# Maxima score products on 64 rows of the array, between the two halves of a transposed product of the other 64 rows

## The edit

`q_stack` loses its copy for each head: the queries of two heads lie in one stack, as the keys do, with no zeros, and are written by one copy of 128 rows in place of two of 64. Both kinds of score product contract over the 64 rows of their head. A `score_ahead` unit is issued 15 steps ahead, not 14, between the two transposed products of `s2`; 15 is odd, so that it is of the other head, in the other 64 rows. The first 15 units of a layer are still issued alone. The zeroing of `q_stack` on GpSimd goes.

```diff
@@ -47,7 +47,8 @@
 PER_PAIR = 4
 PER_GROUP = 2 * GROUP
 NS = 2 * GROUPS * PER_GROUP
-AHEAD = 14
+
+AHEAD = 15
 BLOCKS = NS // GROUP
 MX_RING = 2
 W_RING = 3
@@ -90,7 +91,7 @@
              ("ada_load", 0, 1), ("ada_load", 0, 2), ("b2_load",)]
     steps += [("stats", 0, 0, 0), ("stats", 0, 0, 1), ("aggr", 0, 0, 0), ("sel_set",), ("ln", 0, 0, 0), ("tr", 0, 0, 0),
               ("w_split", 0, W_QKV0), ("w_split", 0, W_QKV1), ("w_split", 0, W_QKV_TAIL)]
-    steps += [("stats", 0, 0, 2), ("stats", 0, 0, 3), ("aggr", 0, 0, 1), ("q_zero",), ("ada_row", 0, 0), ("ada_t", 0, 0),
+    steps += [("stats", 0, 0, 2), ("stats", 0, 0, 3), ("aggr", 0, 0, 1), ("ada_row", 0, 0), ("ada_t", 0, 0),
               ("ln", 0, 0, 1), ("mod", 0, 0, 0), ("split", 0, 0, 0)]
     steps += [("w_load", 0, c) for c in FIRST_LOADS]
     steps += heads_steps(0)
@@ -301,7 +302,7 @@
         w_fc1 = sb("w_fc1", (P, 5, FF), F32R)
         w_fc2 = sb("w_fc2", (P, 2, FT, C), F32R)
         w_stage = sb("w_stage", (P, W_RING, FF))
-        q_stack = sb("q_stack", (P, 2, HP, HALF), F32R)
+        q_stack = sb("q_stack", (P, HP, HALF), F32R)
         k_stack = sb("k_stack", (P, HP, TOK), F32R)
         qk_hi = sb("qk_hi", (P, QK_RING, 2, HALF), F32R)
         qk_lo = sb("qk_lo", (P, QK_RING, 2, HALF), F32R)
@@ -351,7 +352,7 @@
         bank_done, bank_free = sems("bank_done", NBANK), sems("bank_free", NBANK)
 
         const_in, cond_in, x_in_sem, ln_in = sem("const_in"), sem("cond_in"), sems("x_in", 2), sem("ln_in")
-        zeroed, v_ones, sel_step, sel_set, qk_ones, q_zeroed = sem("zeroed"), sem("v_ones"), sem("sel_step"), sem("sel_set"), sem("qk_ones"), sem("q_zeroed")
+        zeroed, v_ones, sel_step, sel_set, qk_ones = sem("zeroed"), sem("v_ones"), sem("sel_step"), sem("sel_set"), sem("qk_ones")
         cond_exp, cond_step, ada_in, b2_in = sem("cond_exp"), sem("cond_step"), sems("ada_in", 3), sem("b2_in")
         ada_step, gate_ready = sem("ada_step"), sem("gate_ready")
         w_in, w_gated, w_high, w_low = sems("w_in", W_RING), sem("w_gated"), sem("w_high"), sem("w_low")
@@ -563,7 +564,7 @@
                     taken_out(sp, "mx", layer, g)
                     for j in range(GROUP):
                         pp, i = divmod(j, 2)
-                        sp.dma_start(q_stack[SIDE * i + KS:SIDE * i + KM, i, p + pp, :].bitcast(F32),
+                        sp.dma_start(q_stack[SIDE * i + KS:SIDE * i + KM, p + pp, :].bitcast(F32),
                                      mx_rows[j:j + 1, r, :, :].bitcast(F32)).then_inc(mx_in[2 * r + pp], 16)
                 elif kind == "x2" and args[0] == LAYERS - 1:
                     tt = args[1]
@@ -607,6 +608,17 @@
                 for i in range(HT):
                     last = tr(ps[0:3 * TAIL, P * i:P * (i + 1)], src[:, i, 2 * P:CREP], ident[:, :])
                 last.then_inc(done, 1)
+
+            def score_ahead(layer, s):
+
+                h, p, qt, i = s // 32, s // 4 % HP, s // 2 % 2, s % 2
+                if s % PER_PAIR == 0:
+                    taken_out(pe, "sel", layer, 0, stack_of(1, p))
+                    taken_out(pe, "sel", layer, 1, stack_of(1, p))
+                    taken_out(pe, "sel", layer, h, stack_of(0, p))
+                ps, done = bank_to_fill(pe, "s1", layer, s)
+                rows, q0 = slice(SIDE * i, SIDE * (i + 1)), P * qt
+                mm(ps[:, :], q_stack[rows, p, q0:q0 + P], k_stack[rows, p, :], start=True, stop=True).then_inc(done, 1)
 
             pe.wait_ge(const_in, 16)
             for step in STEPS:
@@ -676,16 +688,8 @@
                                    Weights(w_qkv, slice(2 * C, 3 * C))).then_inc(done, 1)
                 elif kind == "s1":
                     layer, s = args
-                    h, p, qt, i = s // 32, s // 4 % HP, s // 2 % 2, s % 2
-                    if s % PER_PAIR == 0:
-                        taken_out(pe, "sel", layer, 0, stack_of(1, p))
-                        taken_out(pe, "sel", layer, 1, stack_of(1, p))
-                        taken_out(pe, "sel", layer, h, stack_of(0, p))
-                        if s == 0 and layer == 0:
-                            pe.wait_ge(q_zeroed, 2)
-                    ps, done = bank_to_fill(pe, *step)
-                    q0 = P * qt
-                    mm(ps[:, :], q_stack[:, i, p, q0:q0 + P], k_stack[:, p, :], start=True, stop=True).then_inc(done, 1)
+                    if s < AHEAD:
+                        score_ahead(layer, s)
                 elif kind == "mx":
                     layer, g = args
                     taken_out(pe, "s1", layer, PER_GROUP * g + PER_GROUP - 1)
@@ -701,10 +705,13 @@
                         G = group_no(layer, t // PER_GROUP)
                         pe.wait_ge(mx_in[2 * (G % MX_RING) + p % 2], 32 * (G // MX_RING + 1))
                     ps, done = bank_to_fill(pe, *step)
+                    rows = slice(SIDE * i, SIDE * (i + 1))
                     for a in range(2):
                         kt = 2 * kk + a
-                        last = mm(ps[:, HALF * a:HALF * (a + 1)], k_stack[:, p, P * kt:P * (kt + 1)],
-                                  q_stack[:, i, p, :], start=True, stop=True)
+                        last = mm(ps[:, HALF * a:HALF * (a + 1)], k_stack[rows, p, P * kt:P * (kt + 1)],
+                                  q_stack[rows, p, :], start=True, stop=True)
+                        if a == 0 and t + AHEAD < NS:
+                            score_ahead(layer, t + AHEAD)
                     last.then_inc(done, 1)
                 elif kind == "pv":
                     layer, n, a = args
@@ -841,13 +848,8 @@
                     q_over(act, layer, h, which, p)
                     ps, free = bank_filled(act, *step)
                     both_sides = ps[:, :].rearrange("p (b n) -> p b n", b=2)
-                    if which:
-                        fn(k_stack[:, p:p + 2, HALF * h:HALF * (h + 1)], both_sides, ACT.Copy).then_inc(free, 1)
-                    else:
-                        for i in range(2):
-                            rows = slice(SIDE * i, SIDE * (i + 1))
-                            last = fn(q_stack[rows, i, p:p + 2, :], both_sides[rows, :, :], ACT.Copy)
-                        last.then_inc(free, 1)
+                    dst = k_stack[:, p:p + 2, HALF * h:HALF * (h + 1)] if which else q_stack[:, p:p + 2, :]
+                    fn(dst, both_sides, ACT.Copy).then_inc(free, 1)
                 elif kind == "v_out":
                     layer, tt = args
                     if tt == 0:
@@ -1039,13 +1041,8 @@
                     q_over(dve, layer, h, which, p)
                     ps, free = bank_filled(dve, *step)
                     both_sides = ps[:, :].rearrange("p (b n) -> p b n", b=2)
-                    if which:
-                        v.tensor_copy(k_stack[:, p:p + 2, HALF * h:HALF * (h + 1)], both_sides).then_inc(free, 1)
-                    else:
-                        for i in range(2):
-                            rows = slice(SIDE * i, SIDE * (i + 1))
-                            last = v.tensor_copy(q_stack[rows, i, p:p + 2, :], both_sides[rows, :, :])
-                        last.then_inc(free, 1)
+                    dst = k_stack[:, p:p + 2, HALF * h:HALF * (h + 1)] if which else q_stack[:, p:p + 2, :]
+                    v.tensor_copy(dst, both_sides).then_inc(free, 1)
                 elif kind == "s1":
                     layer, s = args
                     g, pp, qt, i = s // PER_GROUP, s // PER_PAIR % 2, s // 2 % 2, s % 2
@@ -1131,12 +1128,6 @@
                                                  ident_pairs)
                     g.tensor_copy(sel[:, 1, 0, :, :].rearrange("p l (i c) -> p l i c", c=SIDE)[:, :, :, KS:KM],
                                   ident[:, None, None, P - 1:P].to_broadcast([P, 3, 2, 2])).then_inc(sel_set, 1)
-                elif kind == "q_zero":
-                    pool.wait_ge(sel_set, 1)
-                    pool.wait_ge(rstd_done[0], 2)
-                    for i in range(2):
-                        g.memset(q_stack[SIDE * (1 - i):SIDE * (2 - i), i, :, :].bitcast(F32), 0.0).then_inc(q_zeroed, 1)
-                        pool.wait_ge(q_zeroed, i + 1)
                 elif kind == "w_split" and args[1] in TAILS:
                     if args != (0, W_QKV_TAIL):
                         main, tail = split_counts(*args)

```

## The computation

```python
ada = silu(c) @ W_ada + b_ada
shift_msa, scale_msa, gate_msa, shift_mlp, scale_mlp, gate_mlp = split(ada, 6)
h = layernorm(x) * (1 + scale_msa) + shift_msa
q, k, v = h @ W_qkv + b_qkv            # 16 heads of 18
attn = softmax(q @ k.T * 18 ** -0.5)   # 512 x 512 for each head
x = x + gate_msa * ((attn @ v) @ W_proj + b_proj)
h = layernorm(x) * (1 + scale_mlp) + shift_mlp
x = x + gate_mlp * (gelu(h @ W_fc1 + b_fc1) @ W_fc2 + b_fc2)
```

## The kernel as it stood

| | before |
|---|---|
| time, median of 3 runs | 333.75 us |
| time of the profiled execution | 333.18 us |
| its span, slowest of 8 cores | 331.4 us |
| TensorE products busy | 272.7 us (82%) |
| TensorE weight loads busy | 200.1 us (60%) |
| VectorE busy | 191.1 us (58%) |
| ScalarE busy | 146.7 us (44%) |
| GpSimd busy | 106.4 us (32%) |
| mean granted TensorE clock, 8 cores | 0.962 to 1.000 |

### Its profile

The page is one execution under the profiler, slowest core; times in us unless marked ns, Lnnn a source line. Parts: engine busy times, 40 slices in busy tenths (PEclk is TensorE's granted clock), DMA queues, the critical chain, the costliest instruction groups (busy, mean ns, idle before and its releaser), DMA issues.

```text
span 331.4 us, 5584 instructions; the slowest of 8 cores (327.1 to 331.4 us)
## 1 busy us (share of the span) xinstructions
PE 272.7 (82%) x2003; PEld 200.1 (60%) x2003; DVE 191.1 (58%) x399; ACT 146.7 (44%) x287; POOL 106.4 (32%) x85
## 2 busy tenths in 40 slices
PE   0608989989798898796799798889999988985896
PEld 0208846844444465385689797675555554775896
DVE  5292654776854976402855635876868865207431
ACT  1213531466355564745224045276666646635130
POOL 4750007548942900200412000849950002003120
PEclk9999995899999999999999989999999999999999
DMA  5962011225242013000000000044000000000011
GB/s 115 295 140 74 3 21 59 74 63 148 91 137 73 25 38 88 1 2 1 2 0 2 0 0 1 2 127 145 21 1 4 1 4 1 2 0 0 2 36 38
DMA packets 11594, 15.20 MB, mean 46 GB/s; under 512 B 3168, under 2 KB 8772, under 8 KB 11568
## 3 DMA queue, kind: packets, MB, share of 16 engines
q1 hardware_dynamic: 11568, 14.85, 16.2%
HBM read 14.12 MB, written 0.59 MB: 44 GB/s over the span
## 4 chain that ended last, share of the span: by engine, by line
PE 48%; issue 15%; DVE 14%; POOL 10%; ACT 6%; DMA 3%; SPq 3%; POOLq 0%; ACTq 0%; DVEq 0%
PE ps L582 15%; PE ps L770 7%; PE ps L706 5%; PE ps L724 4%; PE ps L688 4%; POOL w_fc L1189 3%; DVE mx L1056 3%; PE ps L667 2%; PE ps L583 2%; DMA w_stage<-L_cond_b_qkv 2%; POOL w_stage L1184 2%; PE ps L625 2%; PE ps L668 2%; SPq L535 1%; ACT uf L914 1%
## 5 line engine op out<-in xcount | busy, mean ns | idle before, releaser
L1056 DVE TENSOR_REDUCE mx<-ps 128x1 f32<-128x512 f32 x128 | 84.8, 684 | 39.3 <-PE ps L688 38.4
L880 ACT ACTIVATE probs<-ps 128x512 f32<-128x512 f32 x128 | 73.3, 591 | 54.0 <-PE ps L706 52.0
L706 PE MATMUL ps<-q_stack,k_stack 128*128 128x256 f32 x256 | 58.4, 312 | 4.9 <-ACT probs L880 4.3
L688 PE MATMUL ps<-k_stack,q_stack 128*128 128x512 f32 x128 | 53.5, 429 | 5.7 <-DVE mx L1056 4.2
L706 PEld LDWEIGHTS ps<-q_stack,k_stack 128*128 128x128 f32 x256 | 40.1, 189 | 27.2 <-issue 13.3
L724 PE MATMUL ps<-probs,v_sb 128*32 128x256 f32 x512 | 40.5, 391 | 1.6 <-ACT probs L880 1.6
L770 PE MATMUL ps<-w_fc,hid 128*128 128x288 f32 x216 | 31.1, 299 | 4.0 <-DVE hid L1113 2.3
L582 PE MATMUL ps<-hpost,w_fc 128*128 128x256 f32 x216 | 31.5, 286 | 1.6 <-DVE hpost L1024 1.6
L770 PEld LDWEIGHTS ps<-w_fc,hid 128*128 128x128 f32 x216 | 29.1, 188 | 5.3 <-POOL hid L1207 2.2
L688 PEld LDWEIGHTS ps<-k_stack,q_stack 128*128 128x128 f32 x128 | 24.7, 195 | 11.6 <-DVE mx L1056 5.5
L582 PEld LDWEIGHTS ps<-hpost,w_fc 128*128 128x128 f32 x216 | 28.3, 191 | 3.8 <-DVE hpost L1024 2.1
(11 more groups left out here) (136 smaller groups left out, 420.2 us busy)
## 6 DMA issues: line engine op xcount, KB each, us to landing
w_stage<-L_cond_W_fc SPq DMA_DIRECT2D x4, 576.0 KB
w_stage<-L_cond_fc_w SPq DMA_DIRECT2D x4, 576.0 KB
uf<-L_cond_ada_w SPq DMA_DIRECT2D x3, 576.0 KB
probs<-L_cond_W_ada SPq DMA_DIRECT2D x2, 576.0 KB
q_stack<-hid SPq DMA_DIRECT2D x64, 2.0 KB
w_stage<-L_cond_W_qkv SPq DMA_DIRECT2D x2, 432.0 KB
residual<-x SPq DMA_DIRECT2D x2, 288.0 KB, 7.0
uf<-L_cond_W_ada SPq DMA_DIRECT2D x1, 576.0 KB
```

Source lines behind the costliest of these rows:

```text
L688: mm(ps[:, :], q_stack[:, i, p, q0:q0 + P], k_stack[:, p, :], start=True, stop=True).then_inc(done, 1)
L706: last = mm(ps[:, HALF * a:HALF * (a + 1)], k_stack[:, p, P * kt:P * (kt + 1)], q_stack[:, i, p, :], start=True, stop=True)
L880: fn(probs[:, n % 2, t % GROUP, :], ps[:, :], ACT.Exp, scale=SCALE).then_inc(free, 1)
L1056: v.tensor_reduce(mx[:, G % MX_RING, qt, 2 * pp + i:2 * pp + i + 1], ps[:, :], AX.X, ALU.max, negate=True).then_inc(free, 1)
```

## Timing with the edit

Change in run time: +6.3%.

The changed kernel takes 354.02 us (median of 4 runs, 352.33 to 356.82 us) where the kernel before takes 333.54 us beside it: 1.063 times as long, 95% interval 1.054 to 1.073. The profiled execution took 355.0 us, its slowest core 353.2 us. In some executions of a kernel the cores of a die show a lower granted clock and the time is longer: the ratios in this document leave those executions out, the median times do not.

The account below looks back on a forecast made before the run. The prediction took TensorE to end most attention waits, with nothing there saturated. Terms of -12 (overlap), -4 (copies) and +5 us (shape changes) gave -11 us, hence 323 us, range 314 to 332 us.

Parts of the forecast that it names:

- The two row halves work at the same time: Score products: maxima product overlaps the transposed pair, hiding up to 29 us of TensorE work; 13 us can count, 12 taken.
- The sum: Whole kernel: 12 us saved by overlap, 4 us by fewer query copies, 5 us lost to array shape changes; -11 us.
- The place inside the pair: Between the transposed products: maxima product, waiting for VectorE to free a bank, holds back the second half; no separate size.
- Shape changes cost 0.19 us each: Full-height products between 64-row ones: perhaps 20 more changes per layer, 8 us of TensorE, 5 us on the path.
- 64 maxima fill well under half of a layer's attention: VectorE in attention: 64 maxima of 684 ns each leave it well short of saturated.
- The second copy goes: Query stack copies: 16 on ScalarE and 16 on VectorE are halved, saving some 4 us on the chain of waits.
- The rival of 341 us: Score products: halves do not overlap, maxima product delays the pair, all shape changes count; about 341 us; slower given 0.08.

Follow-up runs that it names:

- the last experiment: The changed kernel with 128 useless products over all 128 rows added, ahead of waits: 359.02 us, 1.074 times the kernel before the change.

## Review

### Why the prediction was wrong

The main cause: a product that contracts over 64 rows does not keep TensorE's clock up as one over 128 rows does. The change halves the height of all score products, and the time at 1.2 GHz rises from 16 to 64 us on the median core (64 to 81 us in the four executions). With order and place of the change kept and all score products on the same 64 rows, so that nothing overlaps, the kernel took 430.16 us and was at half clock in the whole first attention; the same order with 128 rows took 340.35 us at a clock of about 0.96. The second cause is that place: its 6.8 us are paid with full-height products too.

- **"The two row halves work at the same time": right.** At full clock the three score products of a step, between two groups of value products, take 0.43 us instead of 0.66 us, the 0.23 us that were forecast.
- **The sum held no term for the clock: this step failed.** The prediction took all durations from stretches at 2.4 GHz and carried them over to products of half the height. In stretches at 1.2 GHz a step with value products takes 1.73 us; it takes 1.00 us at full clock, and took 1.23 us before. Every other product of the stretch, value products (0.57 to 1.01 us for eight) and MLP products too, pays as well. A line through the spans and clocks of the eight cores of the profiled execution gives 0.38 us of span for each microsecond at 1.2 GHz, one through all 32 cores of the four executions 0.29 us. By these estimates the 48 us more are worth 14 to 18 us of the measured 20.5 us, most of the loss; the 6.8 us of the place cover the rest.
- **What the change is worth at full clock stays open.** The two lines, carried on to no time at 1.2 GHz, give spans of about 320 and 325 us, where cores of the kernel before that kept the full clock had 326 to 328 us. No core of the changed kernel came under 51 us at 1.2 GHz. In the kernel with the 14 us of full-height work added such a line ends at about 339 us, and less all of the added work that is 325 us. So at full clock the change, with the price of its place in it, may be worth 2 to 7 us; this is an extrapolation and was not run, and it does not reach the 11 us of the sum.
- **The place inside the pair: named as a danger, left out of the sum.** With 128 rows kept and only the place and the distance of 15 steps changed the kernel took 340.35 us, 6.8 us more than before. The maxima product waits 7.8 us for the bank that VectorE's second step on the maxima frees, 1.5 us before, and what stands behind it in the pair waits with it. The distance was not tried apart from the place.
- **"Shape changes cost 0.19 us each": right in size.** In a kernel whose pair and maxima product have different heights, a step with two changes takes 0.86 us instead of 0.47 us. In the change itself only other products between the steps pay: the two transposes of the maxima hold TensorE 0.31 us before the pair starts, 0.13 us before the change. Their sum in the change was not measured.
- **"64 maxima fill well under half of a layer's attention": a little off.** They take 64 x 0.684 = 43.8 us, half of the 86 us between the first and the last transposed product of the first layer. VectorE also held TensorE back where the prediction charged nothing, in the step that empties the transposed maxima.
- **"The second copy goes": right.** 8 copies of 0.598 us on ScalarE and 8 of 0.692 us on VectorE are left, of 16 and 16. VectorE's busy time falls from 191.1 to 184.2 us. What this bought in time was not measured apart.
- **The rival of 341 us** assumed that the halves do not overlap. They do; the kernel was slower by more, for the clock, which this rival does not have, and for the wait inside the pair, which it does.

### What to carry to other kernels

Before packing small products into parts of the array, look at the granted clock. If the products fill a large part of the stage and TensorE also waits for others there, half-height products can cost the full clock for everything around them; zero-padded full-height ones may be the faster choice: here they were, by 14 us at the same order and place (340.35 against 354.02 us), and the overlap of the two halves made up for it only in part. Keep products of different shapes in blocks, and put no product whose bank comes free late between two products that another engine waits for.

### What the hardware showed that was not expected

- The granted clock was lower with products of half the height, and not with less busy time: with TensorE busy 39.89 us of 40 on 64-row score products it was 0.50, with 34.91 us of 40 on 128-row ones, half of whose rows were zeros, it was 1.00. The Trainium skill, TensorE: Matmul & The Clock Gate, section What's actually happening, says that the slow clock is the default and that activity releases it. That more work can raise the clock agrees with the last experiment, but here TensorE was busy all the time by the profile and the slow clock was not released; which of the two clocks is the default, no run here shows.
- Two half-height products at once hold the clock better than the same products one after the other: die medians of 0.907 and 0.905 in the change, 0.699 and 0.696 with the same order and all on the same rows. The order of before, with less overlap, stood at 0.783 and 0.778.
- More work can raise the clock: 128 useless full-height products, put where TensorE waited, brought it from 0.907 and 0.905 to 0.930 and 0.937 and cost some 4 us instead of 14. Whether half-height ones would have done the same was not tried.
- Two changes between 64-row and 128-row shapes cost 0.39 us at full clock: steps with two take 0.86 us instead of 0.47 us.
